# The rotation's cosine product reads the projected tile from PSUM

## The edit

ScalarE no longer copies the whole tile to `rot`; the second of its two swapping copies now gives the signal. VectorE's cosine product takes its first operand from the PSUM bank and writes `rot`. Because VectorE now reads the bank after ScalarE, TensorE waits, ahead of each further tile but the one with index 1, until the cosine products of the tiles that used the bank are done.

```diff
@@ read_tile, ScalarE
                     a.activation(swap[0:64, b, :], p[64:128, :], ACT.Copy)
-                    a.activation(swap[64:128, b, :], p[0:64, :], ACT.Copy)
-                    a.activation(rot[:, b, :], p[:, :], ACT.Copy).then_inc(proj_read, 1)
+                    a.activation(swap[64:128, b, :], p[0:64, :], ACT.Copy).then_inc(proj_read, 1)
@@ cosine, VectorE
                     dve.wait_ge(proj_read, g + 1)
-                    dve.tensor_tensor(rot[:, b, :], rot[:, b, :], cst("cos")[:, half * HALF:(half + 1) * HALF], ALU.mult).then_inc(cos_done, 1)
+                    dve.tensor_tensor(rot[:, b, :], bank[t % 2][:, :], cst("cos")[:, half * HALF:(half + 1) * HALF], ALU.mult).then_inc(cos_done, 1)
@@ project_tile, TensorE
                 if not (isinstance(g, int) and g < 2):
                     pe.wait_ge(proj_read, g - 1)
+                    if t != 1:
+
+                        pe.wait_ge(cos_done, (2 * kv + half) * ROT + max(t - 1, 0))
```

## What the kernel has to compute

```python
def _rope(x):
    ...
    cos = jnp.concatenate([jnp.cos(freqs), jnp.cos(freqs)], axis=-1)
    sin = jnp.concatenate([jnp.sin(freqs), jnp.sin(freqs)], axis=-1)
    x1, x2 = (x[..., :d // 2], x[..., d // 2:])
    rot = jnp.concatenate([-x2, x1], axis=-1)
    return x * cos[None, None] + rot * sin[None, None]
...
q = _rope(q)          # 16 heads of 128
k = _rope(k)          # 4 heads of 128, each shared by 4 query heads
...
o = _lightning_attn(q, k, v)      # chunked linear attention with decay
return jnp.einsum('bse,de->bsd', o, wo)
```

## Baseline

| | before |
|---|---|
| median of 3 runs | 780.13 us (779.93 to 790.29) |
| profiled execution, its own time | 774.69 us |
| profiled execution, span | 772.9 us |
| TensorE matmul busy | 676.8 us (88%) |
| VectorE busy | 577.7 us (75%) |
| ScalarE busy | 296.1 us (38%) |
| GpSimd busy | 409.0 us (53%) |
| granted TensorE clock, mean | 0.93 |
| chain that ended last | PE 51%, DVE 16%, issue 13%, POOL 10%, ACT 4%, DMA 4% |

### One profiled run, no edit

The page is one execution under the profiler, slowest core; times in us unless marked ns, Lnnn a source line. Parts: engine busy times, 40 slices in busy tenths (PEclk is TensorE's granted clock), DMA queues, the critical chain, the costliest instruction groups (busy, mean ns, idle before and its releaser), DMA issues.

```text
span 772.9 us, 14476 instructions
## 1 busy us (share of the span) xinstructions
PE 676.8 (88%) x3612; PEld 486.3 (63%) x3612; DVE 577.7 (75%) x1329; ACT 296.1 (38%) x637; POOL 409.0 (53%) x484
## 2 busy tenths in 40 slices
PE   4998999998998789998997998979998999878854
PEld 4346777776776556665665666764567788745533
DVE  4993898887787697787879768658957566767776
ACT  2212555554455544443453453123233444332102
POOL 1237654444302674683856558520077878377773
PEclk9995999999999999999999999998999999986656
DMA  8588999999995520102102000020029999733332
GB/s 284 209 87 199 284 326 324 339 339 309 297 277 178 168 89 8 61 19 76 54 20 88 7 22 20 21 69 0 1 70 259 352 366 374 271 94 103 102 103 95
DMA packets 75608, 122.94 MB, mean 159 GB/s; under 512 B 11537, under 2 KB 51058, under 8 KB 75314
## 3 DMA queue, kind: packets, MB, share of 16 engines
q1 hardware_dynamic: 46962, 76.86, 32.4%
q0 software_dynamic: 10752, 29.37, 13.5%
q10 hardware_dynamic: 17856, 16.26, 6.6%
HBM read 100.44 MB, written 22.01 MB: 158 GB/s over the span
## 4 chain that ended last, share of the span: by engine, by line
PE 51%; DVE 16%; issue 13%; POOL 10%; ACT 4%; DMA 4%; DVEq 1%; ACTq 0%; POOLq 0%; SPq 0%
PE bank L1603 14%; PE bank L1627 8%; PE bank L1720 7%; POOL xg L706 4%; POOL y_sb L706 4%; PE bank L1669 3%; PE bank L1593 3%; PE bank L1765 3%; PE bank L1613 2%; PE bank L1546 2%; DMA ring_dn<-in_w_dn 2%; DVE o_lo L1298 2%; ACT xg L821 1%; ACT xg L820 1%; DVE arena L1255 1%
## 5 line engine op out<-in xcount | busy, mean ns | idle before, releaser
L597 POOL DMA_INDIRECT xg<-xn_d,token_idx x128 | 126.2, 986 | 42.6 <-POOL token_idx L590 24.9
L640 POOL TENSOR_TENSOR xg<-xg,const 128x512 f32<-128x512 f32 x40 | 54.6, 1365 | 102.7 <-ACT xg L821 73.1
L1603 PE MATMUL bank<-ring_up,xgT 128*128 128x176 f32 (+1 forms) x384 | 96.1, 372 | 4.4 <-DMA ring_dn<-in_w_dn 1.7
L590 POOL COPY token_idx<-tokens 128x1 int32 (+1 forms) x128 | 31.3, 244 | 98.2 <-DVE tokens L1128 48.7
L1603 PEld LDWEIGHTS bank<-ring_up,xgT 128*128 128x128 f32 x384 | 63.8, 191 | 21.5 <-issue 7.0
L1246 DVE TENSOR_TENSOR xg<-xg,const 128x512 f32<-128x512 f32 x40 | 49.6, 1240 | 34.6 <-ACT xg L821 34.5
L742 ACT ACTIVATE xgT<-bank 128x256 f32<-128x256 f32 x128 | 49.1, 384 | 64.6 <-PE bank L1593 60.5
L1168 DVE TENSOR_TENSOR act<-silu_g,bank 128x176 f32<-128x176 f32 (+1 forms) x128 | 37.2, 291 | 48.5 <-ACT silu_g L757 38.6
L757 ACT ACTIVATE silu_g<-bank 128x176 f32<-128x176 f32 (+1 forms) x128 | 36.0, 281 | 74.2 <-PE bank L1603 71.4
L1175 DVE COPY y_sb<-bank 128x256 f32<-128x256 f32 x128 | 53.2, 416 | 3.9 <-PE bank L1627 1.8
L819 ACT ACTIVATE xg<-bank 64x512 f32<-64x512 f32 x40 | 23.8, 594 | 77.7 <-PE bank L1669 75.9
(11 more groups left out here) (243 smaller groups left out, 1698.8 us busy)
## 6 DMA issues: line engine op xcount, KB each, us to landing
y_d<-y_sb ACTq DMA_DIRECT2D x124, 128.0 KB
arena<-in_w_up SPq DMA_DIRECT2D x34, 352.0 KB, 6.0
ring_up<-in_w_up SPq DMA_DIRECT2D x65, 176.0 KB, 6.7
ring_up<-in_w_up SPq DMA_DIRECT2D x32, 352.0 KB
arena<-in_w_dn SPq DMA_DIRECT2D x34, 192.0 KB, 6.5
ring_dn<-in_w_dn SPq DMA_DIRECT2D x65, 96.0 KB, 4.9
arena<-in_w_qkv SPq DMA_DIRECT2D x8, 768.0 KB, 4.4
ring_dn<-in_w_dn SPq DMA_DIRECT2D x32, 192.0 KB
```

What stands on the lines that cost most here:

```text
L597: pool.indirect_dma_start(xg[:, r, :], None, xn_d[l][:, :], bass.IndirectOffsetOnAxis(ap=token_idx[:, r:r + 1], axis=0)).then_inc(x_gather ...
L640: pool.tensor_tensor(swap[:, b, :], swap[:, b, :], cst("sin")[:, half * HALF:(half + 1) * HALF], ALU.mult).then_inc(sin_done, 1)
L1603: ins = pe.matmul(bank[2 + b][:, 0:2 * I], xgT[:, b, k * P:(k + 1) * P], expert_weights(l, r)[0][:, k * 2 * I:(k + 1) * 2 * I], start=(k = ...
```

## Timing with the edit

New time over old: 0.967, so faster.

| | before | after |
|---|---|---|
| median (range, runs) | 780.03 us (779.0 to 790.29, 4) | 755.13 us (749.88 to 759.0, 4) |
| ratio, 95% interval | | 0.967 (0.962 to 0.973) |
| profiled execution, its own time | 774.69 us | 751.52 us |
| profiled execution, span | 772.9 us | 749.7 us |
| TensorE matmul / VectorE busy | 676.8 / 577.7 us | 669.7 / 561.5 us |

The four runs of the changed kernel spread over more than that, 749.88 to 759.0 us, and two of them lie inside the range. The profiled executions differ by 23.2 us, and all of it lies in the attention of layer 0. That stage is bounded here by the first projected tile (239.5 us before, 240.1 us after) and the start of the last transposition of the rows behind it (516.8 and 494.1 us).

What follows compares the result with a forecast made beforehand. The prediction took TensorE to set the pace, with about 29 us of waits as the most to gain. It took 7 plus 8.5 = 15.5 us off 780.1 us, giving 764.6 us, between 756 and 774 us.

Steps and rivals of the forecast that it cites:

- TensorE sets the pace in this stage but waits for VectorE: In the changed stretch, TensorE waits 16.7 us for the rotation's last sum and 12.2 us for VectorE's remainder of the output.
- The size of the faster product: VectorE's cosine product, read from PSUM, should take 683 ns instead of 1217 ns on average, 0.53 us less each.
- the term for the last rotated tile of a half: Scores wait there for VectorE's cosine product; reading it from PSUM gives 1 to 1.5 us in each of seven turns.
- The term for the output's remainder: TensorE's 22 waits for VectorE's remainder of the output, 0.55 us each, mostly shrink by 0.3 to 0.4 us, about 7 us.
- TensorE's new wait: TensorE's wait for the cosine costs nothing in the steady order, under 2 us in five tiles ahead of the first head.
- stalls partly move: The rotation's sum, 961 ns on average, still reads SBUF twice, so not all of the 16.7 us wait was counted.
- second and larger gain: The cosine product read from PSUM: 18.7 us of VectorE over 35 products, 7 to 10 us where scores wait.

## Looking back

### Why the prediction was wrong in size, and what made the kernel faster

The main cause: VectorE's cosine product used to stand still while GpSimd's products ran, because both of its operands lay in SBUF. With one operand in PSUM it no longer does. Its 35 instances in the part of the four key heads (from the first scores to the transposition behind the attention) fell from 1217 to 690 ns on average, all of the longest from 3.12 to 3.20 us among them. With this alone, ScalarE's copy kept, that part took 245.5 us against 261.9 us before and 241.3 us with the whole change: 16.4 of 20.6 us. With the copy alone gone it took 249.4 us (12.5 us). The two overlap by 8.3 us (16.4 + 12.5 - 20.6), as both relieve the same waits. The granted clock of TensorE shifts these figures a little: there were three short stretches at 1.2 GHz in this part before, two after the whole change, one with the copy kept, and each made its place 1.5 to 1.6 us longer. Without them, by estimate, the operand alone gives some 13 of 19 us.

That GpSimd is the partner was shown directly. The kernel before, with only GpSimd's sine product of the last tile held back until the cosine product was done, had that product at 0.86 us instead of 3.12 us in the first head and was faster (ratio 0.988, 0.982 to 0.994). The Trainium skill, "SBUF — State Buffer", section "Who interferes with whom", says that a VectorE instruction with two SBUF inputs contends with a GpSimd instruction that reads SBUF, while one with at most one SBUF input does not, outside VectorE's two-port modes; its section "SBUF: two separate sides" says that the one that starts first keeps the shared ports for its whole instruction and the other blocks fully. On the operands the traces agree: the cosine product with one operand in PSUM took 0.68 to 0.69 us in all 40 cases, beside GpSimd or not. On the order they differ, and the measurement decides: the product of 3.12 us waited for the GpSimd instruction that ran when it came and for the two that followed it as well.

Point by point:

- That TensorE sets the pace in this stage but waits for VectorE was right: its idle time in the heads was 31.1 us, and fell to 17.3 us.
- The size of the faster product was right: 683 ns forecast, 690 ns measured.
- The step that failed is the term for the last rotated tile of a half, where new scores wait for the rotation. It was forecast at 1 to 1.5 us for each of seven turns, 7 to 10 us in all, 8.5 us in the sum. TensorE's wait for the last sum of the rotation fell by 12.0 us, from 16.7 to 4.7 us. I had spread the stall over seven turns and then taken off for stalls that would move. The trace has it in five waits of 3.2 to 3.6 us: one ahead of the first scores, and one in each key head, where the product took 3.1 to 3.2 us. In the three turns of a second half the product already took 0.69 us, and nothing waited. After the change the wait was 0.4 us in three of the heads, 2.2 us in the fourth, where the sum of the rotation met GpSimd instead (2.23 us), and 1.5 us ahead of the first scores.
- The term for the output's remainder, 0.3 to 0.4 us in most chunks, 7 us in all, came out smaller in sum and was put down to the wrong part of the change. The wait fell by 3.7 us, from 14.2 us in 24 waits to 10.5 us in 8. Two kinds hide in this: 19 ordinary waits fell from 10.2 to 2.4 us, and the three behind VectorE's split of the next head's weights rose from 2.1 to 6.2 us; the last two did not change. The forecast had this gain come from ScalarE's earlier signal. With the copy kept, the 19 already fell to 3.7 us; with the copy alone gone, to 5.8 us. So either does most of it, and the faster product more.
- TensorE's new wait was booked as a loss of up to 2 us ahead of the first head. It cost 1.5 us, where TensorE's waits for ScalarE's copies there had cost 2.2 us. The stretch became 2.7 us shorter (15.4 to 12.7 us, both at the full granted clock), of which 1.8 us is the wait ahead of the first scores, counted above. The faster product alone did not do it: with the copy kept, the stretch was 0.8 us shorter.
- A gain of 7.0 us had no place in the sum, which counted waits alone: TensorE's busy time in the stage fell from 240.7 to 233.8 us at the same number of instructions. About 1.5 us of it is the one stretch at 1.2 GHz fewer. A part may be waits as well. TensorE's weight loads, which wait for the same remainder, waited 27.0 us before and 19.0 us after, 8.0 us less, where its matmuls show 3.7 us; a load can wait while the matmul before it still counts as busy, and the ends of matmuls are modelled. How the 7.0 us divide stays open.
- That stalls partly move was right. VectorE's split of the next head's weights took 3.1 us instead of 1.5 to 1.8 us after the change: it now came while GpSimd issued an indirect DMA, and GpSimd's next product went ahead of it. The three chunks that hold it became 3.8 us longer in all, some 1.5 us of which go with a stretch at 1.2 GHz in the third.

Together the waits and the busy time make up the stage: 12.0, 3.7, 0.7 and 7.0 us, against 23.3 us measured. The sum of the forecast was 15.5 us. It missed 3.5 us at the scores, 0.7 us ahead of the first head and 7.0 us in TensorE's busy time, and had 3.3 us too much at the remainder. The medians differ by 24.9 us; the rest is within the spread of the runs (749.88 to 759.0 us after). The kernel became faster as forecast, mostly through the product that the forecast had as its second and larger gain.

### What to carry to other kernels

When VectorE and GpSimd both work on SBUF, look at the longest instance of a product, not only at its mean: a 0.69 us product that takes 3 us each time at the same place of a loop may be standing behind GpSimd. Here such a place was worth its full excess and more, as TensorE waited behind it: 2.85 us in each head (its chunk fell from 10.66 to 7.81 us) for an excess of 2.43 us. Count these places and their waits in the trace instead of spreading a mean over all turns. Reading one operand from PSUM, or ordering GpSimd's products behind VectorE's at that place, took it away here; the second cost one wait. Check afterwards which two-operand instruction now meets GpSimd.

### What the runs showed of the hardware

- VectorE did not get its turn between GpSimd's instructions: it came during one (277.75 to 278.80 us), and two more followed (to 281.06 us) before it could end, 3.12 us in all for a product of 0.69 us. With the copy gone it was 3.54 us.
- GpSimd's issue of an indirect DMA takes part in this, and not only its products. A subtraction of VectorE with two SBUF operands (1.48 us undisturbed) that came 0.34 us after such an issue had begun took 3.08 us, and GpSimd's next product ran ahead of it (changed kernel, 279.22 to 282.64 us). When the subtraction came 0.25 us before the issue, it took 1.48 us and the issue 2.10 us, where it otherwise took 0.94 to 1.29 us (sine held back, 287.23 and 287.48 us).
- The other order costs GpSimd less: its sine product took 1.60 us instead of 1.09 us when VectorE's product had begun 0.05 us earlier (347.14 and 347.19 us with the copy gone).
- One float32 product of 128x512 takes VectorE the same from PSUM (0.69 us) as from SBUF undisturbed (0.69 us); the bank costs nothing there.
- A short stretch in which TensorE's granted clock was 1.2 GHz instead of 2.4 GHz made its chunk 1.5 to 1.6 us longer (7.23 against 5.65 us, 12.16 against 10.65 us).
